# Second deformable layer: third norm's operations in other steps, pixel sum ahead of the masks, and a reordered end with GpSimd additions

### Which function is being tuned?

```python
def _L3_conv_ref(x, w1, gn1_scale, gn1_bias, w_off, b_off, w2, gn2_scale, gn2_bias, w3, gn3_scale, gn3_bias, stride):
    out = conv(x, w1)                                            # 256 -> 64 channels, 1x1
    out = jax.nn.relu(group_norm(out, gn1_scale, gn1_bias))      # first norm, 32 groups
    om = conv(out, w_off, pad=1) + b_off[None, :, None, None]
    off_x, off_y = om[:, :K], om[:, K:2 * K]                     # K = 9 taps
    mask = jax.nn.sigmoid(om[:, 2 * K:])
    ...
    sampled = bilinear_sample(out, py, px) * mask[:, None]
    out = jnp.einsum('bckhw,ock->bohw', sampled, w2.reshape(w2.shape[0], w2.shape[1], K))
    out = jax.nn.relu(group_norm(out, gn2_scale, gn2_bias))      # second norm
    out = conv(out, w3)                                          # 64 -> 256 channels
    out = group_norm(out, gn3_scale, gn3_bias)                   # third norm
    return jax.nn.relu(out + x)
```

### Which lines change?

In the visits: the pixel sum of the second norm's output (`o2_sum`) goes from step 2 to step 1, ahead of `masks` and `apply_mask`, with the third norm's second square sum ahead of it; the third norm's variance (TensorE `var3`, ScalarE `variance3`) from step 3 to step 2; its first scaling (`scale3(.., 0)`) from step 0 of the third visit after the tile to step 3 of the second; both `add_x` to step 2; the relus to steps 0 (`u4`, 1) and 3 (`u3`, 0) of ScalarE. At the end of the program: other orders on all engines, the third norm's variances of `l6` and `l7` in another bank, GpSimd adds `x` for tile `l6`, the third norm's bias of that tile goes into its relu, and the last addition, relu and store of `l7` are made in two halves. The numbers of unused matmuls are other ones.

```diff
--- before.py
+++ after.py
@@ -250,6 +250,8 @@
         first_d, first_abs, first_hat, first_masked = (sem(n) for n in ("first_d", "first_abs", "first_hat", "first_masked"))
         FIRST, REST = slice(0, 2), slice(2, QUADS)
 
+        pool_added, last_added, last_ready = sem("pool_added"), sem("last_added"), sem("last_ready")
+
         LA, LB = Layer(0, False, sem), Layer(1, True, sem)
 
         block = ctx.enter_context(nc.Block())
@@ -315,10 +317,13 @@
             yv = y.rearrange("(k p) (h t n) -> p k h t n", p=P, h=2, t=TILES)
             xt = x[:, :, :].rearrange("p k (h t n) -> p k h t n", h=2, t=TILES)
             for t in [t for l, t in VISITS if l == 1]:
-                for k in range(KD):
+                for k in range(KD if t < TILES - 1 else 1):
                     sp.wait_ge(LB.x_ready, 2 * t + k + 1)
                     sp.dma_start(yv[:, k, :, t, :], xt[:, k, :, t, :]).then_inc(stored, 16)
-            sp.wait_ge(stored, 16 * KD * TILES)
+            for h in range(2):
+                sp.wait_ge(last_ready, h + 1)
+                sp.dma_start(yv[:, 1, h, TILES - 1, :], xt[:, 1, h, TILES - 1, :]).then_inc(stored, 16)
+            sp.wait_ge(stored, 16 * (KD * TILES + 1))
 
 
         @block.gpsimd
@@ -345,6 +350,12 @@
 
             for t in range(TILES - 1):
                 scales3(t)
+
+            l6 = TILES - 2
+            for m in range(KD):
+                po.wait_ge(LB.z_scaled, 2 * l6 + m + 1)
+                v = xpair(l6, m)
+                po.tensor_tensor(v, v, zc[:, l6 % 2, m, :].rearrange("p (h n) -> p h n", h=2), ALU.add).then_inc(pool_added, 1)
 
 
         @block.scalar
@@ -488,6 +499,12 @@
                 v = xpair(t, m)
                 act.activation(v, v, ACT.Relu, bias=0.0 if L.gn else bn[:, 28 + m:29 + m]).then_inc(L.x_ready, 1)
 
+            def relu_added(t, m):
+
+                act.wait_ge(pool_added, m + 1)
+                v = xpair(t, m)
+                act.activation(v, v, ACT.Relu, bias=p256[:, m, 5:6]).then_inc(LB.x_ready, 1)
+
             def c1_copy(t, n):
 
                 act.wait_ge(LB.c1_done, t + 1)
@@ -545,11 +562,11 @@
                     act.wait_ge(LB.z_sum, 2 * t + m - 1)
                 act.activation(zsq[:, m], zc[:, t % 2, m, :], ACT.Square).then_inc(LB.z_sq, 1)
 
-            def variance3(t):
+            def variance3(t, b=2):
                 act.wait_ge(LB.z_var, t + 1)
                 if t > 0:
                     act.wait_ge(LB.z_scale, t)
-                inverse(bank[2][:, S_VAR3:S_VAR3 + 32], small[:, R_Z + 1, 0:32], small[:, R_Z + 4, 0:32],
+                inverse(bank[b][:, S_VAR3:S_VAR3 + 32], small[:, R_Z + 1, 0:32], small[:, R_Z + 4, 0:32],
                         small[:, R_Z + 2, 0:32], LB.z_ve, LB.z_sd)
 
             out1_relu(0)
@@ -590,7 +607,7 @@
                     mu1(a2)
                 if q == 2 and u1 is not None:
                     mean3(u1)
-                if q == 3 and u2 is not None:
+                if q == 2 and u2 is not None:
                     variance3(u2)
                 if q == 3 and a2 is not None:
                     variance1(a2)
@@ -611,6 +628,8 @@
                         square3(u2, 1)
                     if v + 1 < len(VISITS):
                         distances(v + 1)
+                    if u4 is not None:
+                        relu_x(LB, u4, 1)
                 if q == 1:
                     if a1 is not None:
                         relu_x(LA, a1, 0)
@@ -623,33 +642,35 @@
                 if q == 2:
                     if a1 is not None:
                         relu_x(LA, a1, 1)
-                    if u4 is not None:
-                        relu_x(LB, u4, 1)
-                    if u3 is not None:
-                        relu_x(LB, u3, 0)
                 if q == 3:
                     if v + 2 < len(VISITS):
                         mask_exp(v + 2)
                     if u1 is not None:
                         square3(u1, 0)
+                    if u3 is not None:
+                        relu_x(LB, u3, 0)
             l4, l5, l6, l7 = range(TILES - 4, TILES)
+            mu2(l7)
             relu_x(LB, l4, 1)
-            mu2(l7)
             square3(l6, 1)
             square2(l7)
             relu_x(LB, l5, 0)
             variance2(l7)
+            variance3(l6, 3)
             relu2(l7, STEPS + 1)
             relu_x(LB, l5, 1)
             mean3(l7)
-            variance3(l6)
             square3(l7, 0)
             square3(l7, 1)
-            relu_x(LB, l6, 0)
-            relu_x(LB, l6, 1)
-            variance3(l7)
-            relu_x(LB, l7, 0)
-            relu_x(LB, l7, 1)
+            variance3(l7, 3)
+            relu_added(l6, 0)
+            relu_added(l6, 1)
+            act.wait_ge(LB.r_ready, 2 * l6 + 1)
+            act.activation(xpair(l7, 0), xpair(l7, 0), ACT.Relu).then_inc(LB.x_ready, 1)
+            for h in range(2):
+                act.wait_ge(last_added, h + 1)
+                v = xpair(l7, 1)[:, h]
+                act.activation(v, v, ACT.Relu).then_inc(last_ready, 1)
 
 
         @block.tensor
@@ -905,9 +926,9 @@
                                  start=True, stop=True)
                 ins.then_inc(LB.zm_done, 1)
 
-            def var3(t):
+            def var3(t, b=2):
                 pe.wait_ge(LB.z_sum, 2 * t + 2)
-                mm(bank[2][:, S_VAR3:S_VAR3 + 32], g8, small[:, R_Z, 0:32], start=True, stop=True).then_inc(LB.z_var, 1)
+                mm(bank[b][:, S_VAR3:S_VAR3 + 32], g8, small[:, R_Z, 0:32], start=True, stop=True).then_inc(LB.z_var, 1)
 
             pe.wait_ge(c1f_ready, 1)
             off_conv(0, 0)
@@ -959,22 +980,21 @@
                 if q == 1 and v + 2 < len(VISITS):
                     off_conv(v + 2)
             l6, l7 = TILES - 2, TILES - 1
-            pe.wait_ge(LB.z_sd, l6)
             mean2(l7)
-            keep_warm(3, 14)
+            keep_warm(4, 20)
             pe.wait_ge(LB.g_mu, TILES)
             var2(l7)
-            keep_warm(3, 14)
-            pe.wait_ge(LB.g_sd, TILES)
-            mean3(l7)
+            var3(l6, 3)
+            keep_warm(4, 16)
             pe.wait_ge(LB.z_c, 2 * l7)
             conv3(LB, l7, 0)
+            pe.wait_ge(LB.g_sd, TILES)
+            pe.wait_ge(LB.z_sd, l7)
+            mean3(l7)
             conv3(LB, l7, 1, 0)
+            keep_warm(4, 24)
             pe.wait_ge(LB.zm_ready, TILES)
-            var3(l6)
-            keep_warm(3, 30)
-            pe.wait_ge(LB.z_sd, l7)
-            var3(l7)
+            var3(l7, 3)
 
 
         @block.vector
@@ -1268,8 +1288,6 @@
                         add_ffn(tile_of(v, 0), 0)
                     if u2 is not None:
                         square_sum3(u2, 0)
-                    if u3 is not None:
-                        scale3(u3, 0)
                     if u1 is not None:
                         square_sum2(u1)
                 if q == 1:
@@ -1280,31 +1298,31 @@
                         scale2(u1)
                     if a2 is not None:
                         centre1(a2)
+                    if u2 is not None:
+                        square_sum3(u2, 1)
+                    if u1 is not None:
+                        o2_sum(u1)
                     if 1 <= v + 1 < len(VISITS):
                         masks(v + 1)
                         apply_mask(v + 1)
-                    if u3 is not None:
-                        add_x(u3, 0)
                 if q == 2:
                     if a1 is not None:
                         residual(a1, 1)
-                    if u1 is not None:
-                        o2_sum(u1)
                     weights(n + 2)
                     if a2 is not None:
                         square_sum1(a2)
-                    if u2 is not None:
-                        square_sum3(u2, 1)
                     if u3 is not None:
                         scale3(u3, 1)
+                        add_x(u3, 0)
+                        add_x(u3, 1)
                 if q == 3:
                     if u1 is not None:
                         centre3(u1, 0)
                     weights(n + 2)
                     if a2 is not None:
                         scale1(a2)
-                    if u3 is not None:
-                        add_x(u3, 1)
+                    if u2 is not None:
+                        scale3(u2, 0)
                     if v + 2 < len(VISITS):
                         distance(v + 2)
                     if tile_of(v, 0) is not None:
@@ -1312,26 +1330,23 @@
                 if n % 2 == 0 and 2 + n // 2 < TILES:
                     c1_add(2 + n // 2)
             l5, l6, l7 = range(TILES - 3, TILES)
+            scale3(l5, 1)
             sum2(l7, STEPS)
             centre3(l6, 1)
             centre2(l7)
             square_sum3(l6, 0)
-            scale3(l5, 0)
             square_sum2(l7)
+            square_sum3(l6, 1)
             add_x(l5, 0)
             scale2(l7)
-            square_sum3(l6, 1)
-            scale3(l5, 1)
+            add_x(l5, 1)
```

(16 more changed lines are left out.)

### What did one profiled run look like?

How to read it: one execution, slowest core, us unless ns; L and a number is a source line. 1 busy time by engine, 2 the same in 40 slices (tenths; PEclk the granted TensorE clock), 3 DMA queues, 4 the chain that set the end, 5 groups by cost and what they waited for, 6 DMA issues and landing times.

```text
span 583.4 us, 18340 instructions
## 1 busy us (share of the span) xinstructions
PE 515.9 (88%) x7930; PEld 385.5 (66%) x7930; DVE 346.5 (59%) x541; ACT 349.0 (60%) x641; POOL 19.9 (3%) x47
## 2 busy tenths in 40 slices
PE   3799999999979999999999999898988889698780
PEld 1378998999867767666667666566665656465660
DVE  5730003300056677776786776667779698867775
ACT  1233333433367878878878877767766687667532
POOL 0000000000000000000000000000102021010110
PEclk9999999999999999999999999999989889988985
DMA  8899987373000000000000000000001102010303
GB/s 344 324 342 375 418 351 287 132 298 146 0 4 3 2 3 3 3 2 3 1 4 3 2 3 2 3 2 3 2 4 37 60 15 76 1 73 2 145 36 144
DMA packets 13417, 53.40 MB, mean 92 GB/s; under 512 B 2200, under 2 KB 2584, under 8 KB 9248
## 3 DMA queue, kind: packets, MB, share of 16 engines
q1 hardware_dynamic: 13200, 52.18, 23.5%
q10 hardware_dynamic: 144, 0.13, 0.1%
HBM read 43.92 MB, written 8.39 MB: 90 GB/s over the span
## 4 chain that ended last, share of the span: by engine, by line
PE 61%; ACT 13%; DVE 10%; issue 7%; SPq 6%; DMA 2%; POOL 0%; ACTq 0%; POOLq 0%; DVEq 0%
PE psum L818 9%; PE psum L741 9%; PE psum L752 8%; PE psum L867 8%; PE psum L844 8%; PE psum L876 6%; ACT g_sb L472 5%; PE psum L798 4%; PE psum L681 3%; DMA arena<-in_w 2%; SPq L309 2%; DVE arena L1232 2%; DVE st L1145 2%; DVE small L1227 2%; PE psum L904 2%
## 5 line engine op out<-in xcount | busy, mean ns | idle before, releaser
L867 PEld LDWEIGHTS psum<-s_src,g_sb 128*64 128x64 f32 x2560 | 83.4, 143 | 32.9 <-issue 20.6
L867 PE MATMUL psum<-s_src,g_sb 128*64 128x64 f32 x2560 | 92.3, 230 | 0.0
L1145 DVE TENSOR_TENSOR st<-arena 128x576 f32<-128x576 f32 x128 | 90.7, 749 | 0.1
L844 PE MATMUL psum<-c2w,out 64*64 64x320 f32 x1024 | 87.4, 458 | 0.0
L472 ACT ACTIVATE g_sb<-psum 128x640 f32<-128x640 f32 x128 | 83.5, 709 | 0.8 <-PE psum L844 0.6
L464 ACT ACTIVATE s_src<-psum 128x1152 f32<-128x1152 f32 x64 | 72.1, 1126 | 12.2 <-PE psum L823 12.2
L387 ACT ACTIVATE s_src<-psum,b 128x128 f32<-128x128 f32 x128 | 36.6, 369 | 69.5 <-PE psum L741 69.5
L818 PEld LDWEIGHTS psum<-cst,st 128*128 128x128 f32 x512 | 55.5, 142 | 29.0 <-issue 21.4
L818 PE MATMUL psum<-cst,st 128*128 128x128 f32 x512 | 71.2, 282 | 2.6 <-ACT s_src L464 1.3
L741 PE MATMUL psum<-st,arena 128*128 128x128 f32 x512 | 60.0, 275 | 1.3 <-DMA arena<-in_w 1.3
L741 PEld LDWEIGHTS psum<-st,arena 128*128 128x128 f32 x512 | 59.4, 192 | 2.5 <-DMA arena<-in_w 1.7
(11 more groups left out here) (138 smaller groups left out, 592.0 us busy)
## 6 DMA issues: line engine op xcount, KB each, us to landing
arena<-in_w SPq DMA_DIRECT2D x32, 1024.0 KB, 10.4
x<-in_x SPq DMA_DIRECT2D x16, 512.0 KB, 9.8
out_y<-x SPq DMA_DIRECT2D x16, 512.0 KB, 3.1
c2w<-in_c2w SPq DMA_DIRECT2D x1, 640.0 KB, 15.1
cst<-in_consts SPq DMA_DIRECT2D x1, 432.5 KB, 16.8
offw<-in_offw SPq DMA_DIRECT2D x2, 144.0 KB, 14.5
c3w<-in_c3w SPq DMA_DIRECT2D x2, 128.0 KB, 15.1
c1w<-in_c1w ACTq DMA_DIRECT2D x1, 128.0 KB, 3.8
```

The costliest lines, as they stand in the source:

```text
L844: ins = mm(bank[(3, 6)[i] + h][tap * CB:(tap + 1) * CB, 0:GW], out1[r, c:c + PIX], c2w[r, l, tap, :], start=True, stop=True)
L867: ins = mm(bank[5][h * CB:(h + 1) * CB, c:c + PIX], g_sb[:, n % 2, i, h, j * CB:(j + 1) * CB], s_src[:, n % 2, chunk, i * PIX:(i + 1) * PI ...
L1145: dv.tensor_tensor(st[:, 2 * (n % 2) + h, :].rearrange("p (k a b) -> p k a b", k=TAPS, a=IMG_H), spread(hats[:, w % 4, h, q, 1], 3, full), ...
```

### What were the times without the change?

| | |
|---|---|
| time, median of 3 runs | 581.1 us (580.98 to 583.36) |
| profiled execution, its own time | 585.31 us |
| its span | 583.4 us |
| mean granted TensorE clock | 0.962 |
| busy: TensorE, ScalarE, VectorE, GpSimd | 515.9, 349.0, 346.5, 19.9 us |
| last step's sums (L867) start | 541.36 us |
| last relu (L489) starts | 578.85 us |

### Faster or slower?

The kernel now needs 3.7% less time.

The changed kernel takes 562.33 us (median of 4 runs, 561.1 to 564.95), the kernel before 581.66 us (median of 4, 580.98 to 583.36): a ratio of 0.9626, 95% interval 0.9586 to 0.9666 (the two medians alone divide to 0.967). The spans of the two profiled executions are 583.4 and 563.0 us, 20.4 us apart.

What follows compares the result with a forecast made beforehand. It took the second layer's visits, where TensorE waits for VectorE's small statistics, and the serial end to set the time. Visits 8.5 us plus end 8.7 us, summed as 17 us, gave 564 us, 8 times in 10 between 559 and 570.

Steps and rivals of the forecast that it cites:

- the visits, forecast at 8.5 us: Second layer's repeated visits: some 2 us from the square sum's wait plus 6.5 us from the pixel sum.
- the end, forecast at 8.7 us: Program's end: last tile's third-norm variance starts at 563.2 and not 571.91, 8.7 us; chain behind it about as long, 8 us.
- The pixel sum ahead of the masks: Visits: the early sum ends most of TensorE's 6.3 us wait, one more visit gains some; 6.5 us taken.
- I count nothing for TensorE's clock: Whole kernel: no gain or loss from TensorE's clock was put into the sum.
- The square sum: Visits: scaling taken from ahead saves 1.1 us in each of five; ScalarE's moved relu leaves two gaining, some 2 us.
- The third norm's variance a step earlier: Visits: the variance one step earlier gains in one step what it delays in the other; nothing counted.
- The prediction's way to the other side: GpSimd additions some 8 us each, end gains nothing, ScalarE costs 1 us in seven visits: 586 us; slower given 0.03.

### Why was the prediction right in its outcome, and where its steps missed?

The forecast was 564 us; the kernel takes 562.3 us. The main cause of the gain is that TensorE no longer stands waiting in the visits for the second norm's pixel sum, which VectorE made behind the masks and an addition. With that one call moved in the kernel before, and nothing else, the kernel took 574.6 us, 8.1 us less by the ratio to the kernel before (4.2 to 11.9). All changes in the visits together, with the end of the program left as it was, gave 12.5 us (8.7 to 16.3). The visits with second-layer tails (9 to 15) shrank by 12.7 and by 15.3 us in the traces of these two kernels. The reordered end gives the rest, 7.0 us between the traces of before and after.

That the sum came so near is in part luck: the visits, forecast at 8.5 us, gave some 4 us more by the times, and the end, forecast at 8.7 us, gave 1.7 us less.

- **The pixel sum ahead of the masks, forecast at 6.5 us.** The mechanism was right. TensorE's waits for the sum fell from 6.3 to 0.7 us. By the times the size is not off (8.1 us, 4.2 to 11.9); by the traces it was too small (12.7 us, but that compares the fastest execution with one 3.7 us above its median). The step that failed is "I count nothing for TensorE's clock". The kernel before ran five of these visits at a mean granted clock of 0.87 to 0.94, that is partly at 1.2 GHz and not 2.4. In the visit behind the 3.3 us wait the third norm's mean took 1.87 us in place of 1.06, and the next tap products 2.41 us in place of 1.31; that visit took 27.0 us before, and takes 22.1 us with the call moved.
- **What the clock is worth by itself.** With unused matmuls filling the waits of the kernel before, the clock was 1.00 in all visits, and the time stayed within its interval (ratio 0.9944 to 1.0016). Visits 13 and 14, where the unused matmuls ended with the wait and held nothing up, tell the two apart: 52.3 us before, 50.0 us with the waits filled at clock 1.00, 46.0 us with the sum early, also at 1.00. So 2.3 us of that is the clock and 4.0 us the sum's lateness, part of which the slow clock had hidden: visit 13 showed no wait for the sum before only because TensorE came late itself. In two other visits of the filled kernel the unused matmuls ran on past the sum, by 1.7 and 1.1 us, so its time understates what the clock is worth. TensorE: Matmul & The Clock Gate of the Trainium skill, in "HAM oscillation — how this bites in real kernels", says that an idle gap ahead of a group of matmuls can put the array back to its slow clock and that the group behind the gap pays. The trace with only the sum moved agrees in two visits, with 2.40 us for 40 matmuls that take 1.39 us at full clock, soon after a wait of 1.6 us; in three other visits of it the same wait is followed by no fall.
- **The square sum, forecast to gain in two visits of five, 2 us in all.** Right in mechanism. TensorE's wait for it fell from 1.6 to 0.5 us in each of the five, the 1.1 us of the forecast, but in the three visits in which ScalarE has the relu between the absolute value and the variance the time came back as a wait of 1.5 us (0.4 before) for ScalarE's eviction. With all changes in the visits they are 2.5 us shorter than with only the sum moved. That holds the clock as well, which rose from 0.93 to 1.00 in visits 11 and 12 and fell from 1.00 to 0.89 in visit 15. In two of the three visits with the relu, 13 and 14, both kernels have a clock of 1.00, and there the lengths are 23.67 and 22.39 us against 23.91 and 22.13: no gain, as forecast.
- **The third norm's variance a step earlier, forecast as neutral.** TensorE's wait for evictions ahead of the third convolution was 0.75 us in step 3; it is 0.56 us in step 2 now, and 0 in step 3 where looked at. No kernel had this move alone, so it isn't separated.
- **The end, forecast at 8.7 us up to the last root and about nothing behind it.** Measured 6.65 us (30.55 us from the last step's sums to the root, now 23.9) and 0.35 us. The forecast missed two terms, both of unused matmuls ahead of work that was ready. Centring came 0.8 us later than forecast, behind unused matmuls that ran on when its convolution could have started. The last variance then waited 1.35 us behind 48 more of them (square sums done at 550.06 us, matmul at 551.41). Of the 6.65 us, 2.85 us are the two relus that stood on ScalarE between the variance's matmul and the root (3.30 us before, 0.45 us now). The other 3.8 us are made up of 0.5 us by which centring begins sooner after the last sums, and 4.5 us between the start of the centrings and the end of the square sums, less 1.2 us that the matmul now waits longer behind the square sums. The 4.5 us were, before, a wait of 1.94 us of VectorE for GpSimd's refinement of the tile ahead, and a scaling and an addition of some 1.15 us each of that tile.
- **GpSimd's additions.** The prediction's way to the other side priced them at 8 us each. That was wrong: each takes 2.35 us, against 1.28 us on VectorE. They still bring nothing to speak of. With both back on VectorE the end is 35.3 us and not 35.0, because VectorE has room for the first while TensorE still clears its unused matmuls, and the second costs its chain about 0.9 us there, where on GpSimd it holds VectorE's refinement for 0.8 us (its first operation took 0.98 us in place of 0.19). When the variance came 1.2 us earlier (fewer unused matmuls), that hold grew to 2.0 us (the operation took 2.21 us) and ate the gain whole, the end staying at 35.0 us; with that addition on VectorE as well the end was 34.0 us. The time of that last kernel, 563.2 us, can't be told from the changed kernel's.

What stays open: the halved last addition, relu and store were not tried alone; the change behind the root is 0.35 us with all of them and the 0.8 us hold together. Nor is it shown when the clock falls: with the same code in the visits, the trace of the changed kernel has 0.93 in visit 14 and 1.00 in visit 15, and the trace with the old end has 1.00 and 0.89.

### What carries over to other kernels?

A small reduction that TensorE will wait for goes ahead of VectorE work that itself waits for another engine, above all where the sum's input is ready first; the price of leaving it late is the wait, at times a slow clock behind it, and further waits that the slow clock hides. Matmuls without use keep the clock up, but filling a wait doesn't shorten the chain that makes it, and a batch that outlasts the wait delays what it was meant to speed. Before an operation goes from VectorE to GpSimd, look at what VectorE does at that moment: if it is the critical chain, a long operation beside it can cost as much as it takes away, and here it did.

### What did the runs show of the hardware?

An addition of 128x1024 on GpSimd, both inputs in SBUF, stops a VectorE operation that reads two SBUF inputs until it ends, even one of 32 columns that takes 0.19 us otherwise. With fewer unused matmuls GpSimd ran from 549.38 to 551.72 and VectorE's 32 columns from 549.56 to 551.77; in the changed kernel 551.27 to 553.62 and 552.68 to 553.66; with that addition on VectorE the operation took 0.18 us. It goes the other way round too: in the kernel before, a GpSimd operation of 32 columns took 1.32 us (542.33 to 543.65) beside VectorE's addition (542.28 to 543.56), and 0.24 us elsewhere. The centrings (PSUM and SBUF inputs) that ran beside the first addition took 2.36 us for two, as without it (2.35). SBUF — State Buffer of the Trainium skill, in "Who interferes with whom", states it as an exclusive lock and not as shared bandwidth: a VectorE instruction with two SBUF inputs contends with a GpSimd instruction that reads SBUF, and one with at most one SBUF input does not. The traces agree in both.

TensorE's granted clock fell to the 1.2 GHz level soon after waits as short as 1.3 to 1.6 us, for some 3 us of full work behind them, but not after every such wait: in the kernel with only the pixel sum moved, a wait of 1.61 us stood in five visits and the clock fell in two. Once, with all changes in the visits, it fell (matmuls of 1.31 us taking 2.41) with no wait over 0.5 us in the 8 us ahead. In the kernel before, after a wait of 1.33 us that ended at 431.91 us (length, busy times, PEclk):

```profile
431.00:432.50 1.50, 0.59 (x6) 0.59 (x6) 1.50 (x4) 0.00 (x0) 0.00 (x0) 1.00 0.00 0
432.50:434.00 1.50, 1.50 (x18) 0.95 (x21) 1.50 (x3) 0.83 (x2) 0.00 (x0) 0.93 0.00 0
434.00:437.00 3.00, 3.00 (x48) 2.22 (x40) 1.45 (x2) 2.52 (x4) 0.00 (x0) 0.50 0.00 0
437.00:438.50 1.50, 1.50 (x11) 0.66 (x8) 0.20 (x1) 0.00 (x0) 0.00 (x0) 0.94 0.47 169
```

The engine is busy without a gap at the slow level, so the loss stands behind the wait and is not seen in it.
